# Delta-rule attention on one core: L leaves for DRAM before its diagonal is set, the leaf solver sets it, and two of four solution tiles are transposed

## The chip, the cores and the metric

The kernel runs on one core of one Trainium2 chip. The metric is the time of one execution on the device, in microseconds, taken as the median of several runs. Five engines work side by side, each on its own list of instructions: TensorE (PE; its weight loads are listed as PEld), VectorE (DVE), ScalarE (ACT), GpSimd (POOL) and SyncE (SP, which here only issues DMAs). They wait for one another through semaphores. All loops of the attention phase are unrolled or written out in a fixed order per engine, so each engine meets its work in exactly the order of the code.

## What is computed

A small hybrid network on x of 32 sequences x 256 tokens x 128 features: attention, a feed-forward block, a state-space block, and the feed-forward block again, each with a layer norm ahead of it and a residual sum behind it. The change touches the attention alone, a gated delta rule:

```python
k = k / jnp.maximum(jnp.linalg.norm(k, axis=-1, keepdims=True), 1e-12)
alpha = jax.nn.sigmoid(x @ Wa + ba); beta = jax.nn.sigmoid(x @ Wb + bb)
gate = jax.nn.sigmoid(x @ Wg + bg)
def step(S, ins):
    q_t, k_t, v_t, a_t, b_t, g_t = ins
    kkT = k_t[:, :, None] * k_t[:, None, :]
    trans = a_t[:, :, None] * (I - b_t[:, :, None] * kkT)
    vkT = v_t[:, :, None] * k_t[:, None, :]
    S = jnp.einsum('bij,bjk->bik', S, trans) + b_t[:, :, None] * vkT
    o = jnp.einsum('bc,bcd->bd', q_t, S) * g_t
    return (S, o)
```

The kernel doesn't step through the tokens. For each tile of 128 tokens it forms a triangular matrix L from the scaled products of the keys, inverts it, and gets the solution of the recurrence from the inverse (R) and the values by matmuls; a sequence is two tiles, and the second is corrected by what the first leaves in it.

## The kernel before

**Groups and halves.** The 64 tiles are 16 groups of four tiles (two sequences). The attention is a software pipeline of 19 halves (`in_order`, L413). In half h every engine works, in a fixed order, on up to five groups at once: `nxt` = group h+1 (layer norm), `b` = group h (keys, decays, and L), `s` = group h-1 (inverting the 16 x 16 leaves of L), `i` = group h-2 (merging the leaves into the inverse of a whole tile, levels 4, 5 and 6), `e` = group h-3 (solution, outputs, residual).

**The way of L.** VectorE writes L of group `b` into `LT` as its last work on that group in the half (`gated`, L1015, called at L1090: semaphore `LTraw_done`). GpSimd then sets the diagonal of the four tiles to 1 with an affine select over 128 x 512 (L585: `LT_done`); this is the last thing in GpSimd's half, behind the leaf steps of group `s`. SyncE copies the finished tiles to a scratch in DRAM (L490, `LT_out`), and reads back the 32 diagonal blocks of 16 x 16 as rows of a tile `leafV` (L501, `leaf_in`). TensorE later reads `LT` itself (L1482, L1531, L1599).

**The leaf.** In the next half GpSimd inverts the 32 blocks by substitution: 14 steps of two instructions each (L556 and L560, one after the other through the counter `leaf_step`). After the third step it takes the reciprocal key norms of group `b` in between (L579, `kinv_done`), for which it waits for VectorE's sum (L1050). VectorE waits for the last step, forms `leafR` = 2I - V (L1095, a two-input instruction on 32 x 256), and SyncE writes that to DRAM (L486, `R_out`) and reads it back spread over four tiles (L496, `R_in`); in the half after that VectorE transposes it (L1040) and the merging begins.

**GpSimd's half, in order:** xb = x + bias of the output projection for group `e` (L569, 128 x 512), the layer norm's variance and reciprocal root for `nxt` (L540, L543, waits for VectorE's mean and variance), three leaf steps, `kinv` (L579), eleven leaf steps, affine select (L585).

**VectorE's half, in order (what matters here):** statistics of `nxt`, keys of `b`, `shift` of `nxt` (L988, two inputs, waits for L543), L1040, values (L1043), key norms (L1048, L1050), correction of the second tiles (L1055, `v1_done`), L1065 (keys times `kinv`), decays (L1071), PT (L1015), L1083, L1005, L (L1015), `leafR` (L1095), og (L1102, waits for nothing but L1095 by then), L1108, the residual sum x (L1114, waits for TensorE's L1606).

**TensorE's half (what matters here):** L1500, L1508 (w0 = solution of the first tile of each sequence), L1515, L1522, L1531 (correction), L1482, then L1543: WT, the transposed solution of all four tiles, for which it waits for `v1_done`; L1489, L1553 (needs L1065), and so on to L1596, L1599, L1606 (output projection, needs og), L1611, L1615. For a first tile WT is the transpose of w0, and w0 stands in SBUF as `w0tok` from ScalarE's copy (L759).

**SyncE's half, in order:** write `leafR` out (L486), write L out (L490), read R back (L496), read the leaf blocks (L501). Each `wait_ge` on SyncE holds what stands behind it.

Of the kernel before, what the change touches and what calls it, by code (L numbers as in the profile page):

```python
# [12 lines left out]
P = 128  # L13
TILES = BATCH * SEQ // P
GROUP_TILES = 4
# [57 lines left out]
def build(nc, x_in, Wq, bq, Wk, bk, Wv, bv, Wa, ba, Wb, bb, Wg, bg, Wo, bo,  # L73
# [7 lines left out]
    with ctx:  # L81
# [204 lines left out]

        GROUPS = PAIRS * STREAMS
        TILE_LEAF = LEAF * P + LEAF
        LEAF_STEPS = 2 * (LEAF - 2)

        def group_at(n):

# [131 lines left out]
        def _(sp):  # L424
# [55 lines left out]

            def leaves_half(b, s, i, e, nxt):

                if s is not None:
                    n, k = s
                    sp.wait_ge(leaf_done, done(n))
                    sp.dma_start(dram_leaves(R_dram[k % 2]), leaf_grid(leafR[k % 2][:, :])).then_inc(R_out, 16)  # L486
                if b is not None:
                    n, k = b
                    sp.wait_ge(LT_done, done(n))
                    sp.dma_start(dram_tiles(LT_dram[k % 2]), tile4(LT[k][:, 0:GROUP])).then_inc(LT_out, 16)  # L490
                if s is not None:
                    n, k = s
                    sp.wait_ge(WT_mm, done(n - 2))
                    sp.wait_ge(T_done, done(n - 2))
                    sp.wait_ge(R_out, landed(n))
                    sp.dma_start(tile4(Rm[k % 2]), dram_tiles(R_dram[k % 2])).then_inc(R_in, 16)  # L496
                if b is not None:
                    n, k = b
                    sp.wait_ge(LT_out, landed(n))
                    sp.wait_ge(leaf_done, done(n - 2))  # L500
                    sp.dma_start(leaf_grid(leafV[k % 2][:, :]), dram_leaves(LT_dram[k % 2])).then_inc(leaf_in, 16)  # L501

            in_order(leaves_half)

# [25 lines left out]
        def _(pool):  # L530
# [14 lines left out]
            def leaf_steps(n, k, first, last):  # L545

                V = leaf_grid(leafV[k % 2][:, :])
                for s in range(first, last):
                    below = LEAF - 1 - s
                    prod = leaf_tmp[:, 0:s * below].rearrange("r (c t) -> r c t", t=below)  # L550
                    at = LEAF_STEPS * n + 2 * (s - 1)
                    if s == 1:
                        pool.wait_ge(leaf_in, landed(n))
                    if at > 0:
                        pool.wait_ge(leaf_step, at)
                    nc.gpsimd.tensor_tensor(prod, V[:, s:s + 1, s + 1:LEAF].broadcast_to([leaf_rows, s, below]),  # L556
                                            V[:, 0:s, s:s + 1].broadcast_to([leaf_rows, s, below]),
                                            ALU.mult).then_inc(leaf_step, 1)
                    pool.wait_ge(leaf_step, at + 1)
                    nc.gpsimd.tensor_tensor(V[:, 0:s, s + 1:LEAF], V[:, 0:s, s + 1:LEAF], prod,  # L560
                                            ALU.subtract).then_inc(leaf_step, 1)

            def attention_half(b, s, i, e, nxt):

                if e is not None:
                    n, k = e
                    pool.wait_ge(xb_done, done(n - 2))
                    pool.wait_ge(x_done, done(n - 2))
                    nc.gpsimd.tensor_tensor(tile4(xb[k % 2]), tile4(x_all[:, at_cols(n)]),  # L569
                                            bo_row[:, :].unsqueeze(1).broadcast_to([P, GROUP_TILES, P]),  # L570
                                            ALU.add).then_inc(xb_done, 1)
                if nxt is not None:
                    ln_rstd_of(*nxt)
                if s is not None:
                    leaf_steps(*s, 1, 4)
                if b is not None:
                    n, k = b
                    pool.wait_ge(kmax_done, done(n))
                    nc.gpsimd.tensor_tensor(kinv[k % 2], kss[k % 2], half_neg[:, 0:GROUP_TILES], ALU.pow).then_inc(kinv_done, 1)  # L579
                if s is not None:  # L580
                    leaf_steps(*s, 4, LEAF - 1)
                if b is not None:
                    n, k = b
                    pool.wait_ge(LTraw_done, done(n))
                    nc.gpsimd.affine_select(out=tile4(LT[k][:, 0:GROUP]), in_=tile4(LT[k][:, 0:GROUP]),  # L585
                                            compare_op=ALU.not_equal, fill=1.0, base=0,
                                            pattern=[[0, GROUP_TILES], [-1, P]], channel_multiplier=1).then_inc(LT_done, 1)

            ln_rstd_of(0, 0)
            pool.wait_ge(attn_in, 16 * ATTN_DMAS)  # L590
# [866 lines left out]
        def _(pe):  # L1457
# [35 lines left out]
            def attention_half(b, s, i, e, nxt):  # L1493
# [43 lines left out]
                    times_M(n, k, 4, Z4_mm)  # L1537
                if e is not None:
                    n, k = e
                    pe.wait_ge(v1_done, done(n))  # L1540
                    pe.wait_ge(og_done, done(n - 1))
                    for t in range(GROUP_TILES):
                        last = mm(end_bank[2][:, cols(t)], vtok[k % 2][:, cols(t)], Rm[k % 2][:, cols(t)], start=True, stop=True)  # L1543
                    last.then_inc(WT_mm, 1)
                if i is not None:
# [366 lines left out]
```

## Time and profile before

| what | us |
|---|---|
| median of 3 runs | 896.44 |
| lowest, highest | 891.09, 898.82 |
| the profiled execution's own time | 890.48 |
| span in its profile (first to last instruction) | 888.6 |
| busy in the span: PE, DVE, ACT, POOL | 783.3, 627.1, 537.4, 562.5 |

An engine's rows give the start and the duration of an instruction (or of several of a kind together, x4), and in brackets how long its engine sat idle before it and what ended that. The attention fills the span up to about 348 us; the rest is the two feed-forward blocks and the state-space block, which the change leaves as they are. TensorE's granted clock is given in tenths of full speed.

### The profile page before, as it was taken

What the parts mean: (1) busy time and instruction counts of PE and PEld (TensorE: products, weight loads), DVE (VectorE), ACT (ScalarE), POOL (GpSimd) and SP (SyncE); (2) the same over time, 40 slices, a digit from 0 to 9 for tenths busy, and PEclk for the clock granted to TensorE, in tenths of its full rate; (3) what the DMA queues carried; (4) which work ended last, traced back from release to release, by engine and by line L of the source; (5) the groups of instructions that cost most, each with busy time, mean ns of one, the idle gap of its engine ahead of it and who ended that gap; (6) DMA issues with size and microseconds to landing.
All of it is one profiled execution on the core that took longest, in us unless ns stands there. A gap on an engine that the chain in (4) does not pass through costs nothing. (4 is left out here: it accounts for less than half of the span.)

```text
span 888.6 us, 16307 instructions
## 1 busy us (share of the span) xinstructions
PE 783.3 (88%) x5274; PEld 557.7 (63%) x5274; DVE 627.1 (71%) x1740; ACT 537.4 (60%) x1036; POOL 562.5 (63%) x899
## 2 busy tenths in 40 slices
PE   1379999999999895999748999999999999959997
PEld 1268888888888773666534456555555555546665
DVE  1356778777778643888665868988787776537885
ACT  2224443344344324989645878888888787728885
POOL 0266566666766611887632488769778866757785
PEclk9859999999999899999956999999999999979999
DMA  7411211111121100000000000000000000000112
GB/s 215 110 27 31 51 28 28 41 42 27 28 54 28 28 14 1 1 1 0 2 0 7 0 2 7 3 1 1 8 1 1 8 1 1 1 0 25 47 48 72
DMA packets 57740, 22.07 MB, mean 25 GB/s; under 512 B 20960, under 2 KB 57312, under 8 KB 57664
## 3 DMA queue, kind: packets, MB, share of 16 engines
q1 hardware_dynamic: 57664, 21.13, 9.2%
q8 instruction: 38, 0.62, 0.3%
q14 instruction: 38, 0.31, 0.1%
HBM read 11.49 MB, written 9.63 MB: 24 GB/s over the span
## 5 line engine op out<-in xcount | busy, mean ns | idle before, releaser
L1352 DVE SCALAR_TENSOR_TENSOR arena<-bank,convw_sb,arena 128x510 f32<-128x510 f32 (+2 forms) x192 | 142.6, 745 | 37.3 <-ACT arena L876 32.5
L644 POOL TENSOR_TENSOR arena<-arena 128x768 f32<-128x768 f32 x64 | 115.0, 1817 | 12.9 <-ACT arena L903 12.9
L621 POOL TENSOR_TENSOR arena<-ff,arena 128x512 f16<-128x512 f32 x64 | 73.7, 1161 | 23.1 <-ACT arena L844 21.0
L556 POOL TENSOR_TENSOR leaf_tmp<-leafV 32x14 f32<-32x14 f32 (+6 forms) x224 | 56.2, 251 | 33.0 <-DMA leafV<-LT_dram 17.8
L741 ACT ACTIVATE xn<-x_all,shift,rstd 128x128 f32<-128x128 f32 x136 | 55.6, 480 | 33.3 <-DVE shift L988 33.2
L1734 PE MATMUL bank<-xnT,win_sb 128*128 128x512 f32 x128 | 72.5, 651 | 3.2 <-DVE arena L1352 3.2
L839 ACT ACTIVATE ff<-bank 128x512 f32<-128x512 f32 x96 | 56.3, 586 | 30.9 <-PE bank L1645 30.7
L540 POOL TENSOR_TENSOR var_eps<-mv,eps_cols 128x4 f32<-128x4 f32 x34 | 7.6, 223 | 105.0 <-DVE mv L981 86.5
L748 ACT ACTIVATE ff<-bank 128x256 f32<-128x256 f32 (+2 forms) x80 | 34.0, 425 | 66.0 <-PE bank L1489 37.5
L560 POOL TENSOR_TENSOR leafV<-leafV,leaf_tmp 32x14 f32<-32x14 f32 (+6 forms) x224 | 62.6, 279 | 17.5
L897 ACT ACTIVATE arena<-bank 128x384 f32<-128x384 f32 x128 | 60.1, 491 | 21.9 <-PE bank L1750 21.7
L1178 DVE SCALAR_TENSOR_TENSOR ff<-bank,ff 128x512 f32<-128x512 f32 x96 | 64.7, 684 | 10.0 <-ACT ff L839 9.4
L733 ACT ACTIVATE xnT<-bank 128x512 f32<-128x512 f32 x34 | 20.2, 596 | 77.8 <-PE bank L1476 77.8
L650 POOL TENSOR_TENSOR arena<-arena 128x512 f32<-128x512 f32 x32 | 40.3, 1272 | 38.2 <-DVE arena L1359 37.9
L1015 DVE SCALAR_TENSOR_TENSOR arena<-bank,arena 128x256 f32<-128x256 f32 (+1 forms) x128 | 44.6, 411 | 25.0 <-PE bank L1561 16.0
L876 ACT ACTIVATE arena<-bank,convb_sb,convw_sb 128x512 f32<-128x512 f32 x64 | 49.9, 779 | 12.0 <-PE bank L1734 12.0
L1761 PE MATMUL bank<-arena 128*64 128x256 f32 (+1 forms) x512 | 48.5, 332 | 1.7 <-DVE x_all L1224 1.2
L1476 PE MATMUL bank<-tab,xn 128*128 128x128 f32 x136 | 24.6, 311 | 27.8 <-issue 16.5
L1761 PEld LDWEIGHTS bank<-arena 128*64 128x64 f32 x512 | 31.8, 136 | 24.3 <-issue 13.7
L1644 PE MATMUL bank<-xh,gate 128*128 128x512 f16 x96 | 37.7, 393 | 8.6 <-DVE xl L1163 7.9
L1747 PE MATMUL bank<-never,ident 128*128 128x384 f16 x128 | 42.4, 331 | 0.6 <-ACT arena L897 0.6
L844 ACT ACTIVATE arena<-ff 128x512 f16<-128x512 f32 x64 | 39.8, 622 | 3.4 <-DVE ff L1178 3.4
(202 smaller groups left out, 2260.6 us busy)
## 6 DMA issues: line engine op xcount, KB each, us to landing
LT_dram<-arena SPq DMA_DIRECT2D x16, 256.0 KB, 2.4
ff<-R_dram SPq DMA_DIRECT2D x16, 256.0 KB, 2.9
out<-x_all SPq DMA_DIRECT2D x8, 512.0 KB, 3.2
x_all<-in_L_attn_a_x SPq DMA_DIRECT2D x7, 512.0 KB, 7.0
tab<-in_tables SPq DMA_DIRECT2D x1, 513.0 KB, 5.2
x_all<-in_L_attn_a_x SPq DMA_DIRECT2D x2, 256.0 KB, 3.1
R_dram<-tab SPq DMA_DIRECT2D x2, 256.0 KB, 2.7
leafV<-LT_dram SPq DMA_DIRECT2D x16, 32.0 KB, 2.6
```

The source lines that it names most:

```text
L556: nc.gpsimd.tensor_tensor(prod, V[:, s:s + 1, s + 1:LEAF].broadcast_to([leaf_rows, s, below]), V[:, 0:s, s:s + 1].broadcast_to([leaf_rows, ...
L560: nc.gpsimd.tensor_tensor(V[:, 0:s, s + 1:LEAF], V[:, 0:s, s + 1:LEAF], prod, ALU.subtract).then_inc(leaf_step, 1)
L621: nc.gpsimd.tensor_tensor(of_block(hl[u], j), hidT[u][:, j, :], of_block(hh[u], j), ALU.subtract).then_inc(hl_done[u], 1)
L644: nc.gpsimd.tensor_tensor(score[h], cb[g % 2], hgam[h], ALU.mult).then_inc(score_done, 1)
L741: last = nc.scalar.activation(xn[u][:, cols(t)], x_all[:, n % GROUPS * GROUP + t * P:n % GROUPS * GROUP + (t + 1) * P], ACT.Identity, scal ...
L839: nc.scalar.activation(silu_g[u][:, j, :], bank[u][(1, 3, 1)[j]][:, :], ACT.Silu, scale=DEQUANT).then_inc(silu_done[u], 1)
L876: nc.scalar.activation(xbc[r][b % 2], conv_bank[r % 2][:, :], ACT.Identity, scale=convw_sb[:, r, TAPS - 1:TAPS], bias=convb_sb[:, r:r + 1] ...
L897: nc.scalar.activation(hgam[h][:, batch * TRI:(batch + 1) * TRI], step_bank[batch][:, 0:TRI], ACT.Exp).then_inc(hgam_done, 1)
L1178: nc.vector.scalar_tensor_tensor(hidT[u][:, j, :], bank[u][(2, 0, 2)[j]][:, :], DEQUANT, silu_g[u][:, j, :], ALU.mult, ALU.mult).then_inc( ...
L1352: nc.vector.scalar_tensor_tensor(acc_of[:, :, s:SEQ], src_of[:, :, 0:SEQ - s], convw_sb[:, r, TAPS - 1 - s:TAPS - s], acc_of[:, :, s:SEQ], ...
L1734: mm(conv_bank[r % 2][:, :], win_sb[:, INNER + r * P:INNER + (r + 1) * P], xnT[b % XNT_SETS][:, :], start=True, stop=True).then_inc(conv_m ...
L1761: last = mm(y_bank[r][k * HEAD_DIM:(k + 1) * HEAD_DIM, batch * SEQ + c * P:(batch + 1) * SEQ], x_of[:, 2 * batch + c, h * HEAD_DIM:(h + 1) ...
```

## The change

L is written to DRAM as VectorE leaves it, without its diagonal, and this DMA is now the first in SyncE's half, waiting for `LTraw_done` and no longer for `LT_done`. The read of the leaf blocks moves ahead of the read of R. The leaf solver sets the diagonal of `leafV` itself with a strided memset, once per group (so there are 29 counted steps instead of 28). The affine select on `LT` remains, but a half later and in another place in GpSimd's order: between the reciprocal root of the layer norm and the first leaf step, behind a wait for the write to DRAM; the first leaf step waits for it. On TensorE the solution tiles 0 and 2 of a group become transposes of `w0tok` ahead of the wait for `v1_done`, and two of four matmuls of L1543 remain behind it.

```diff
-        LEAF_STEPS = 2 * (LEAF - 2)
+        LEAF_STEPS = 2 * (LEAF - 2) + 1
             def leaves_half(b, s, i, e, nxt):
 
+                if b is not None:
+                    n, k = b
+                    sp.wait_ge(LTraw_done, done(n))
+                    sp.dma_start(dram_tiles(LT_dram[k % 2]), tile4(LT[k][:, 0:GROUP])).then_inc(LT_out, 16)
                 if s is not None:
                     n, k = s
                     sp.wait_ge(leaf_done, done(n))
                     sp.dma_start(dram_leaves(R_dram[k % 2]), leaf_grid(leafR[k % 2][:, :])).then_inc(R_out, 16)
                 if b is not None:
                     n, k = b
-                    sp.wait_ge(LT_done, done(n))
-                    sp.dma_start(dram_tiles(LT_dram[k % 2]), tile4(LT[k][:, 0:GROUP])).then_inc(LT_out, 16)
+                    sp.wait_ge(LT_out, landed(n))
+                    sp.wait_ge(leaf_done, done(n - 2))
+                    sp.dma_start(leaf_grid(leafV[k % 2][:, :]), dram_leaves(LT_dram[k % 2])).then_inc(leaf_in, 16)
                 if s is not None:
                     ...
                     sp.dma_start(tile4(Rm[k % 2]), dram_tiles(R_dram[k % 2])).then_inc(R_in, 16)
-                if b is not None:
-                    n, k = b
-                    sp.wait_ge(LT_out, landed(n))
-                    sp.wait_ge(leaf_done, done(n - 2))
-                    sp.dma_start(leaf_grid(leafV[k % 2][:, :]), dram_leaves(LT_dram[k % 2])).then_inc(leaf_in, 16)
 ...
-                    at = LEAF_STEPS * n + 2 * (s - 1)
+                    at = LEAF_STEPS * n + 2 * (s - 1) + 1
                     if s == 1:
                         pool.wait_ge(leaf_in, landed(n))
-                    if at > 0:
-                        pool.wait_ge(leaf_step, at)
+                        pool.wait_ge(LT_done, done(n))
+                        if n > 0:
+                            pool.wait_ge(leaf_step, at - 1)
+                        nc.gpsimd.memset(leafV[k % 2][:, 0:LEAF * LEAF:LEAF + 1], 1.0).then_inc(leaf_step, 1)
+                    pool.wait_ge(leaf_step, at)
 ...
                 if nxt is not None:
                     ln_rstd_of(*nxt)
                 if s is not None:
+                    n, k = s
+                    pool.wait_ge(LTraw_done, done(n))
+                    pool.wait_ge(LT_out, landed(n))
+                    nc.gpsimd.affine_select(out=tile4(LT[k][:, 0:GROUP]), in_=tile4(LT[k][:, 0:GROUP]),
+                                            compare_op=ALU.not_equal, fill=1.0, base=0,
+                                            pattern=[[0, GROUP_TILES], [-1, P]], channel_multiplier=1).then_inc(LT_done, 1)
                     leaf_steps(*s, 1, 4)
                 ...
                 if s is not None:
                     leaf_steps(*s, 4, LEAF - 1)
-                if b is not None:
-                    n, k = b
-                    pool.wait_ge(LTraw_done, done(n))
-                    nc.gpsimd.affine_select(out=tile4(LT[k][:, 0:GROUP]), in_=tile4(LT[k][:, 0:GROUP]),
-                                            compare_op=ALU.not_equal, fill=1.0, base=0,
-                                            pattern=[[0, GROUP_TILES], [-1, P]], channel_multiplier=1).then_inc(LT_done, 1)
 ...
                 if e is not None:
                     n, k = e
+                    pe.wait_ge(og_done, done(n - 1))
+                    for t in range(BATCHES):
+                        nc.tensor.transpose(end_bank[2][:, cols(2 * t)], w0tok[k % 2][:, cols(t)], ident)
                     pe.wait_ge(v1_done, done(n))
-                    pe.wait_ge(og_done, done(n - 1))
-                    for t in range(GROUP_TILES):
+                    for t in range(1, GROUP_TILES, 2):
                         last = mm(end_bank[2][:, cols(t)], vtok[k % 2][:, cols(t)], Rm[k % 2][:, cols(t)], start=True, stop=True)
```

## Rows read from the trace of the kernel before

**Rows 1.** Busy time per engine (and instructions), clock, DMA, of twelve steady halves
```profile
87.27:296.02 208.75, 202.66 (x1537) 176.40 (x1536) 164.62 (x481) 88.11 (x192) 139.52 (x397) 1.00 0.15 35
```

**Rows 2.** Timeline of SyncE's DMA issues: start, duration, line, tiles
```profile
87.27 0.32 SPq L486 DMA_DIRECT2D R_dram<-leafR  x1
...
279.31 0.48 SPq L490 DMA_DIRECT2D LT_dram<-arena  x1
...
281.74 0.32 SPq L501 DMA_DIRECT2D leafV<-LT_dram  x1
...
296.02 0.32 SPq L486 DMA_DIRECT2D R_dram<-leafR  x1
```

**Rows 3.** Timeline of GpSimd in the half from 279 to 296
```profile
283.05 1.02 POOL L543 TENSOR_TENSOR rstd<-var_eps,half_neg 128x4 f32<-128x4 f32 x1
284.12 0.20 POOL L556 TENSOR_TENSOR leaf_tmp<-leafV 32x14 f32<-32x14 f32 x1
...
286.41 1.01 POOL L579 TENSOR_TENSOR arena<-arena,half_neg 128x4 f32<-128x4 f32 x1 [0.55 <-DVE arena L1050]
...
295.09 0.63 POOL L585 TENSOR_SCALAR_AFFINE_SELECT arena<-arena 128x512 f32<-128x512 f32 x1
295.69 1.45 POOL L569 TENSOR_TENSOR arena<-x_all,bo_row 128x512 f32<-128x512 f32 x1
```

**Rows 4.** Timeline of VectorE in the same half, and L written just before it
```profile
275.67 1.39 DVE L1015 SCALAR_TENSOR_TENSOR arena<-bank,arena 128x256 f32<-128x256 f32 x4
...
284.18 0.17 DVE L988 SCALAR_TENSOR_TENSOR shift<-mv,rstd 128x4 f32<-128x4 f32 x1
284.27 0.70 DVE L1040 STREAM_TRANSPOSE ff<-ff 128x512 f32<-128x512 f32 x1
...
295.16 0.83 DVE L1095 SCALAR_TENSOR_TENSOR leafR<-leafV,tab 32x256 f32<-32x256 f32 x1 [1.01 <-POOL leafV L560]
295.92 0.67 DVE L1102 TENSOR_TENSOR arena<-bank,arena 128x512 f32<-128x512 f32 x1
```

**Rows 5.** Timeline of TensorE in the same half
```profile
279.61 1.16 PE L1606 MATMUL bank<-wo_sb,arena 128*128 128x128 f32 x8
...
286.71 1.16 PE L1543 MATMUL bank<-ff,arena 128*128 128x128 f32 x8 [0.32 <-DVE arena L1055]
287.70 1.00 PE L1489 MATMUL bank<-ff 128*128 128x64 f32 x8
288.54 0.60 PE L1553 MATMUL bank<-tab,arena 128*128 128x128 f32 x4
...
296.70 1.16 PE L1606 MATMUL bank<-wo_sb,arena 128*128 128x128 f32 x8
```

**Rows 6.** GpSimd waiting for leaf blocks: total, times, longest (100 to 300); early half
```profile
POOL leaf_tmp L556 <- DMA leafV<-LT_dram: 8.5, 9, 1.3
...
75.95 0.20 POOL L556 TENSOR_TENSOR leaf_tmp<-leafV 32x14 f32<-32x14 f32 x1 [2.14 <-DMA leafV<-LT_dram]
```

**Rows 7.** L1095's and L1248's shortest, median, longest (ns); timelines of VectorE and GpSimd
```profile
L1095 DVE SCALAR_TENSOR_TENSOR leafR<-leafV,tab x16: 392/830/849, 52.0 to 314.3; 32x256 f32<-32x256 f32 x16
...
314.28 0.39 DVE L1095 SCALAR_TENSOR_TENSOR leafR<-leafV,tab 32x256 f32<-32x256 f32 x1
319.77 1.26 POOL L569 TENSOR_TENSOR arena<-x_all,bo_row 128x512 f32<-128x512 f32 x1 [5.46 <-DVE x_all L1114]
...
L1248 DVE SCALAR_TENSOR_TENSOR dt_nabs<-dt_z x4: 224/578/1768, 450.0 to 629.6; 128x64 f32<-128x64 f32 x4
...
551.66 1.27 POOL L691 TENSOR_TENSOR arena<-arena 128x512 f32<-128x512 f32 x1 [0.74 <-ACT arena L892]
552.08 0.93 DVE L1248 SCALAR_TENSOR_TENSOR dt_nabs<-dt_z 128x64 f32<-128x64 f32 x1
```

**Rows 8.** DMAs from issue to landing, sixteen each: L486 above, L496 below
```profile
DMA to landing us min/median/max: 1.7/1.7/3.5
...
DMA to landing us min/median/max: 2.7/2.9/3.7
```

## Prediction

> **What bounds the kernel now.** I read the busy times by stretch first, then the timelines of one steady half engine by engine, then the waits. In twelve steady halves, from the issue of one R at 87.27 to that of the twelfth after it at 296.02 [rows 2], TensorE is busy 202.66 of 208.75 us and GpSimd 139.52 [rows 1]. That looks like a kernel bound by TensorE, and a change that takes matmuls from it should pay. The timelines say otherwise: a half takes 208.75 / 12 = 17.40 us, and a chain that crosses GpSimd, VectorE and TensorE is about as long. I follow it from og (VectorE, L1102) round to the next og, with the rows of the half from 279 to 296.
>
> - og to the output projection: og takes 0.67, and I allow 0.05 for the hand-over (L1095 starts 0.03 after the leaf's end): 0.72. In this half L1606 comes 0.78 after og's start, because the matmuls ahead of it are just done then [rows 4, 5].
> - L1606 at 279.61 to the end of the reciprocal root, 283.05 + 1.02 = 284.07: 4.46 (residual, statistics, variance lie between) [rows 3, 5].
> - from there to `kinv` at 286.41: 2.34. GpSimd has done its first three leaf steps by 285.86 and waits 0.55 for VectorE, whose path is shift, L1040, values, norms [rows 3, 4].
> - `kinv` to the end of the leaf, marked by the select that follows at 295.09: 8.68, to which 0.04 belong that the select starts ahead of the last step's end: 8.72 [rows 3].
> - leaf end (295.13) to og at 295.92: 0.79, for L1095 lies between [rows 4].
>
> Sum 0.72 + 4.46 + 2.34 + 8.72 + 0.79 = 17.03. TensorE's own circle, L1606 to L1606, is 296.70 - 279.61 = 17.09 with 0.32 of it waiting for `v1_done` at L1543 [rows 5]. So two chains of 17.0 to 17.1 run side by side, and the 0.3 to 0.4 by which the mean half is longer is a third thing: GpSimd waiting for the leaf blocks from DRAM, 8.5 us in nine halves, 1.3 at most [rows 6]. What such a wait has beyond the 0.55 above lengthens the half.
>
> **Part by part. The DMA of L.** It goes out when L is written, 275.67 + 1.39 = 277.06, and no longer at 279.31: 2.2 us earlier [rows 2, 4]. The blocks were asked for 2.43 after that issue (281.74) and stood ready by 284.12 at the latest, without a wait [rows 2, 3]; the slowest came 1.3 late. All of them now land before the reciprocal root is done. This removes the wait: 12 x (17.40 - 17.03) = 4.4 us. The read of R stands behind the read of the blocks on SyncE, but that one is ready as soon as R is written out, 1.7 before R's own read may start [rows 8]: nothing.
>
> **The select, moved.** It costs GpSimd 0.63 [rows 3] wherever it stands; it has 4 us of idle per half. What counts is its neighbour. It will start as the root ends, at 284.07, and `shift` (L988) starts 0.11 later with two inputs in SBUF [rows 3, 4]. L1095 is such an instruction too: 0.39 alone, 0.83 in the median, and in the half shown the select runs beside its start, 295.09 to 295.72; L1095 ends 0.27 after that [rows 4, 7]. L1248, 0.22 at the shortest, took 0.93 beside a GpSimd instruction that ended at 552.93, and ended 0.08 after it [rows 7]. So a VectorE instruction with two SBUF inputs waits out a GpSimd instruction that is under way. `shift` then ends at 284.70 + 0.06 = 284.76, not 284.35: VectorE's path to `kinv` is 0.41 longer. GpSimd's own: select to 284.70, memset and its wait at most like one leaf instruction, 1.74 / 6 = 0.29 (from 284.12 to 285.86 there are six), then 1.74: 286.73 [rows 3]. VectorE's 286.82 decides: +0.41. Bounds: +0.32 if `shift` is not held, +0.41 if it is.
>
> **What the select leaves behind.** The instruction behind the last leaf step is now xb (L569), and it is that which L1095 meets. xb is 1.26 long by itself, the select 0.63 [rows 3, 7]. If L1095 waits for all of it, og comes 0.63 later. Lower bound: L1095 gets in first and takes 0.39, a gain of 0.44. I take +0.63, since L1248 waited to the end of a GpSimd instruction of 1.27 that adds or multiplies 128 x 512 as xb does, and since xb today starts 0.03 before the select's end in spite of its own two waits, so it will not be late at the door [rows 3, 7].
>
> The Trainium skill, "SBUF — State Buffer", section "Who interferes with whom", says that a VectorE instruction with two SBUF inputs contends with a GpSimd instruction that reads SBUF and not with one that only writes it, and that whichever issues first holds the shared port for its whole instruction. By that rule the memset holds nobody and xb holds L1095 for its full length, as in the sum; without the rule the wait behind xb could be anything between the bounds above. The trace agrees for the select (0.83 against 0.39).
>
> **The transposes.** Four matmuls of L1543 take 0.99 (286.71 to 287.70), so two take 0.50; four transposes take at most 0.60 [rows 5], two about 0.3, in the 0.32 in which TensorE waits for `v1_done` anyway. TensorE's circle falls to about 16.6. In the steady halves that is worth nothing while the other chain is longer; it buys slack ahead of og. In the last three halves, where no leaf is left, it should show: about 0.7 in all (two halves by up to 0.5, less what the late `shift` takes).
>
> **The sum.** New half: 17.03 + 0.41 + 0.63 = 18.07, against 17.40: 12 x 0.67 = +8.0. Ahead of 87.27 the early L lets the leaf start up to 1 us sooner (GpSimd waits 2.14 there, at 75.95 [rows 6]), of which VectorE's norms let through some 0.4, and xb takes 0.63: +0.2. End -0.7. Together +7.5 us, so 890.48 + 7.5 = 898.0 on the profiled execution's own time. This lies 6 us below the median shown, 896.44; by the median the sum is 903.9. The runs spread from 891.09 to 898.82, and the waits for DRAM are part of what can differ between them; the new half holds none. I take 900, nearer to the first.
>
> **Rivals.** *L1095 is not held longer than today* (+0 in place of +0.63): half 17.44, +0.5 in the steady halves, -0.4 at the start, -0.7 at the end: 890 to 896. For it: nothing but that no row has these two together.
>
> *No lock bites* (faster): half 17.03 - 0.44 + 0.32 = 16.91, 12 x -0.49 = -5.9, start -0.8, end -0.7: 883 by the profiled time, 889 by the median. Against it are L1095's own rows.
>
> *R comes late* (slower): L1095 ends at leaf end + 0.86 + 0.63 = 1.49, R goes out, lands 1.7 later, is read back, 2.9 more [rows 8]: 6.1. L1040 wants it at leaf end + 1.42 + 0.72 + 4.46 + 0.65 = 7.25 (L1040 starts 0.20 after the root today, 0.41 later then). Slack 1.15. At the longest landing of R's write, 3.5, the slack is gone by 0.65, and each 0.65 per half is 7.8 us: 908. It decides from 2.9 on. For it: the write of R now shares SyncE's queue with the blocks' read; against: L's 256 KB no longer follow right behind R.
>
> **How the numbers follow.** Changes of under 1% (9 us) can hardly be told from none here. Forecast (both waits, half near 18.07): 0.62, of which 0.10 lies over 1% above the time before, since on the median's base the sum ends at 904 and a half of 18.2 is enough. L1095 as today: 0.12, nearly all within 1%. No lock: 0.08, three quarters of it faster by over 1%. R late: 0.18, slower. That gives faster 0.08, same 0.64, slower 0.28. The range runs from the no-lock case on the median's base, 889, to R late, 908; the forecast's own is 896 to 905.
>
> **What would show it.** Right: L1095 near 1.46 and ending about 0.27 after xb; `shift` near 0.6 in the steady halves; issues of L486 about 18.1 apart; no GpSimd wait on `leafV` beyond the first halves; TensorE waiting for og at L1606 by about 1 us. Wrong: L1095 at 0.4 with a half under 17 (the lock), or VectorE waiting for R at L1040 (R late). Halves of 17.4 with both waits seen would mean that the chain above isn't the one that sets the beat.

## The result and the profile after

The kernel after takes 899.71 us in the median of 20 runs (896.9 to 907.74), the kernel before 896.4 us in as many (888.04 to 900.73). The ratio is 1.0047, with a 95% interval of 1.0024 to 1.0069: 0.5% slower, inside the 1% that was called no change, and near the predicted 900. The two profiled executions are further apart, 890.48 and 897.85 us; their spans differ by 7.4, and this is where the 7.4 lie:

| stretch | before | after | difference | predicted |
|---|---|---|---|---|
| start to the third issue of R | 87.27 | 86.58 | -0.69 | +0.2 |
| twelve steady halves | 208.75 | 217.56 | +8.81 | +8.0 |
| from there to the end of the attention | 52.84 | 52.26 | -0.58 | -0.7 |
| the rest of the program | 539.74 | 539.60 | -0.14 | 0 |

The twelve steady halves of after, against [rows 1] (a stretch, its length, busy time and instructions of PE, PEld, DVE, ACT and POOL, granted clock, DMA):

```profile
86.58:304.14 217.56, 203.08 (x1512) 174.00 (x1512) 177.08 (x481) 88.10 (x192) 139.31 (x408) 1.00 0.14 34
```

A half now takes 217.56 / 12 = 18.13 us (18.07 was predicted). TensorE and GpSimd are about as busy as before; VectorE is busy 12.5 us longer with the same 481 instructions. That is time in which its instructions stand and are held. The timelines of one half show which. GpSimd, against [rows 3]:

```profile
271.97 1.02 POOL L543 TENSOR_TENSOR rstd<-var_eps,half_neg 128x4 f32<-128x4 f32 x1
272.96 0.64 POOL L581 TENSOR_SCALAR_AFFINE_SELECT arena<-arena 128x512 f32<-128x512 f32 x1
273.71 0.12 POOL L557 MEMSET leafV<- 32x16 f32 x1
273.91 0.20 POOL L559 TENSOR_TENSOR leaf_tmp<-leafV 32x14 f32<-32x14 f32 x1
...
275.40 0.25 POOL L563 TENSOR_TENSOR leafV<-leafV,leaf_tmp 32x36 f32<-32x36 f32 x1
275.76 1.02 POOL L588 TENSOR_TENSOR arena<-arena,half_neg 128x4 f32<-128x4 f32 x1
...
284.28 0.21 POOL L563 TENSOR_TENSOR leafV<-leafV,leaf_tmp 32x14 f32<-32x14 f32 x1
284.46 1.26 POOL L572 TENSOR_TENSOR arena<-x_all,bo_row 128x512 f32<-128x512 f32 x1
```

The memset starts without any idle time before it: the leaf blocks are there. Behind the last leaf step stands xb (now L572), where the select stood. VectorE beside it, against [rows 4]:

```profile
273.09 0.52 DVE L991 SCALAR_TENSOR_TENSOR shift<-mv,rstd 128x4 f32<-128x4 f32 x1
273.54 0.70 DVE L1043 STREAM_TRANSPOSE ff<-ff 128x512 f32<-128x512 f32 x1
...
275.44 0.25 DVE L1053 TENSOR_SCALAR arena<-arena 128x4 f32<-128x4 f32 x1
...
284.53 1.47 DVE L1098 SCALAR_TENSOR_TENSOR leafR<-leafV,tab 32x256 f32<-32x256 f32 x1 [1.26 <-POOL leafV L563]
285.92 0.67 DVE L1105 TENSOR_TENSOR arena<-bank,arena 128x512 f32<-128x512 f32 x1
```

`shift` takes 0.52 and ends at 273.61, as the select does (273.60). `leafR` (now L1098) takes 1.47 and ends at 286.00, 0.28 after the end of xb at 285.72. A third instruction is a little longer than before: L1053, the last step of the key norms, for which `kinv` waits, takes 0.25 where it took 0.17 in the half of [rows 4] (L1050 there). It ends at 275.69, 0.04 after the leaf step beside it on GpSimd. TensorE, against [rows 5]:

```profile
268.53 1.16 PE L1611 MATMUL bank<-wo_sb,arena 128*128 128x128 f32 x8 [0.76 <-DVE arena L1105]
...
275.23 0.39 PE L1545 MATMUL bank<-tab,arena 128*128 128x128 f32 x2
276.06 0.71 PE L1548 MATMUL bank<-ff,arena 128*128 128x128 f32 x4 [0.44 <-DVE arena L1058]
276.61 1.00 PE L1492 MATMUL bank<-ff 128*128 128x64 f32 x8
...
286.65 1.16 PE L1611 MATMUL bank<-wo_sb,arena 128*128 128x128 f32 x8 [0.76 <-DVE arena L1105]
```

With these rows the prediction's chain can be walked again: output projection at 268.53 to the end of the root at 272.99, 4.46; to `kinv` at 275.76, 2.77 (2.34 before); to the end of the leaf at 284.49, 8.73; to og at 285.92, 1.43 (0.79 before); to the output projection at 286.65, 0.73. Sum 18.12, which is the distance of the two projections. So the chain closes, and TensorE is the one that waits in it. Its waits from 100 to 300 (who waited for whom: us in total, times, longest):

```profile
PE bank L1611 <- DVE arena L1105: 8.4, 11, 0.8
PE bank L1548 <- DVE arena L1058: 4.8, 11, 0.4
```

No line of that view has GpSimd waiting for `leafV`, where before there were nine such waits [rows 6], and none has VectorE waiting for R.

### The profile page after: what moved, and what is told of

Same layout as the page of the kernel before. It is cut to its first block and busy times, and to the rows that moved or that the text cites. A ratio compares the mean times of both kernels' runs of the same rounds, so it can differ in the third digit from the quotient of the medians.

```text
span 896.0 us, 16260 instructions
## 1 busy us (share of the span) xinstructions
PE 784.6 (88%) x5242; PEld 555.2 (62%) x5242; DVE 639.8 (71%) x1740; ACT 537.3 (60%) x1036; POOL 562.6 (63%) x915
```

## The experiments

Three numbers are given of each kernel: the usual steady half (the distance of two issues of R), the mean duration of `leafR` or `shift` between 90 and 300, and the time (median, lowest and highest of its runs, then the median of the kernel before that ran beside it, their ratio and its 95% interval). Edits are shown against the kernel after, unless the text says otherwise. The theory to be tested is the prediction's: two VectorE instructions with two SBUF inputs are held by a GpSimd instruction that runs beside them, 0.63 and 0.41 per half, and the early L gives back about 0.37.

**leafR without its neighbour.** xb is made to wait until `leafR` is done:

```diff
                     pool.wait_ge(x_done, done(n - 2))
+                    if n + 1 < GROUPS:
+                        pool.wait_ge(leaf_done, done(n + 1))
                     nc.gpsimd.tensor_tensor(tile4(xb[k % 2]), ...
```

> The changed kernel, with one wait more: GpSimd starts xb only when VectorE's leafR is done, so the two can't overlap; xb then falls into the 4.1 us in which GpSimd waits for the mean anyway. Theory (leafR is held for all of xb, and that lies on the chain that sets the half): leafR takes 0.40 instead of 1.47, the half falls from 18.12 to 17.05, and the time by some 13 us to about 886. Rival (the half is set by something else, say the read of R, and leafR only fills a gap): leafR falls as well but the half stays above 17.8 and the time within 3 us of the changed kernel's.

Measured: 891.83 us (887.99 to 896.46) against 897.06, ratio 0.9952, interval 0.9924 to 0.998. `leafR` falls to its own length (VectorE's groups from 90 to 300: count, busy us, mean ns, idle time before them):

```profile
L1100 DVE SCALAR_TENSOR_TENSOR leafR<-leafV,tab 32x256 f32<-32x256 f32 x12 | 5.0, 413 | 15.1 <-POOL leafV L563 15.1
```

The half is 17.28 to 17.30 but for two, of 17.38 and 18.30, where 17.05 was expected, and the time is 6 us above the 886 expected: the cause is the right one, but of the 1.06 that `leafR` got shorter the half shows only 0.84. Something else came to be the bound 0.2 above the chain through the leaf. It is a chain through `kinv`. GpSimd's timeline of this kernel:

```profile
251.71 1.02 POOL L590 TENSOR_TENSOR arena<-arena,half_neg 128x4 f32<-128x4 f32 x1 [1.12 <-DVE arena L1055]
...
268.99 1.02 POOL L590 TENSOR_TENSOR arena<-arena,half_neg 128x4 f32<-128x4 f32 x1
```

VectorE's, in the half of 18.30, to which the first of these two lines belongs:

```profile
249.54 0.71 DVE L1045 STREAM_TRANSPOSE ff<-ff 128x512 f32<-128x512 f32 x1 [1.00 <-DMA ff<-R_dram]
```

And TensorE's:

```profile
253.56 0.66 PE L1560 MATMUL bank<-tab,arena 128*128 128x128 f32 x4
...
261.76 1.16 PE L1613 MATMUL bank<-wo_sb,arena 128*128 128x128 f32 x8
```

R came 1.00 late there, which is why GpSimd waits 1.12; what follows that `kinv` isn't touched by it. From `kinv`, by way of VectorE's product of the keys with it (L1070), to the matmul that needs it, 1.85; from there TensorE runs through its list to the output projection without waiting, 8.20; to the end of the root (266.22) 4.46; to `kinv` 2.77. Sum 17.28. The last term holds the delay of the select.

**shift without its neighbour.** The select goes ahead of the layer norm, into GpSimd's idle time behind xb:

```diff
-                if nxt is not None:
-                    ln_rstd_of(*nxt)
                 if s is not None:
                     n, k = s
                     pool.wait_ge(LTraw_done, done(n))
                     ...
+                if nxt is not None:
+                    ln_rstd_of(*nxt)
+                if s is not None:
                     leaf_steps(*s, 1, 4)
```

> The changed kernel, with the select on L moved ahead of the layer norm's two instructions on GpSimd, into the wait for the mean. Theory (the select holds shift, and with it the norms and kinv): shift takes 0.16 instead of 0.52, kinv starts 2.34 after the root's end instead of 2.77, the half falls to 17.7 and the time by about 5 us to 894. Rival (the select costs by its own 0.64 on GpSimd ahead of the leaf): kinv comes 0.64 sooner, half 17.5. Rival (hidden): half 18.1.

Measured: 896.74 us (890.94 to 903.57), ratio 1.0014, interval 0.9976 to 1.0053; half 17.62 to 17.66 but for one of 17.86. VectorE's group of `shift`, as above:

```profile
L992 DVE SCALAR_TENSOR_TENSOR shift<-mv,rstd 128x4 f32<-128x4 f32 x12 | 1.8, 153 | 0.0
```

`shift` is at its own length and `kinv` starts 2.32 after the root's end (251.76 to 254.08), not 2.77. The half is 0.48 shorter, 0.45 of it ahead of `kinv`: 0.37 are `shift`, and 0.08 the last step of the key norms, which is back at 0.17. The prediction's 0.41 had the first too large and left out the second. Not all of this is the hold: with the select ahead of the leaf steps GpSimd itself was done with the third step only at 275.65, and by that alone `kinv` could start no earlier than 2.63 after the root's end (in a half of the kernel before in which GpSimd was late, it starts 0.03 ahead of that step's end). So the select's own length would have cost 0.31 of the 0.45 without any hold; the edit takes out both and doesn't tell them apart.

**Both,** the two edits above together:

```diff
+                    if n + 1 < GROUPS:
+                        pool.wait_ge(leaf_done, done(n + 1))
                     nc.gpsimd.tensor_tensor(tile4(xb[k % 2]), ...
...
-                if nxt is not None:
-                    ln_rstd_of(*nxt)
                 if s is not None:
                     ...
+                if nxt is not None:
+                    ln_rstd_of(*nxt)
+                if s is not None:
                     leaf_steps(*s, 1, 4)
```

> Both edits together: xb waits for leafR, the select stands between xb and the layer norm. Theory: the two savings add up, 18.12 - 1.06 - 0.43 = 16.63, which is where TensorE's own circle of about 16.6 begins to hold: half 16.7, about 880, faster than the kernel before by over 1%. Rival (TensorE or the DMAs of R set a floor of 17.0 or more): half 17.0 to 17.2, about 886.

Measured: 884.55 us (881.44 to 892.89), ratio 0.9896, interval 0.9851 to 0.9941; half 16.82 to 16.85 but for two of 16.96 and 17.00; the time is 4.5 above the 880 expected. This is 1.0% faster than the kernel before, and 1.7% in the medians than the kernel after. The new order was worth something after all, once its two collisions are out; but `leafR` is held in the kernel before as well (0.83), and that kernel with this hold alone removed was not run. The half is not the 16.7 expected, for the chain through `kinv` remains: 17.28 less the 0.45 between 2.77 and 2.32. GpSimd's timeline:

```profile
254.41 1.27 POOL L574 TENSOR_TENSOR arena<-x_all,bo_row 128x512 f32<-128x512 f32 x1 [0.62 <-DVE leafR L1101]
255.63 0.65 POOL L581 TENSOR_SCALAR_AFFINE_SELECT arena<-arena 128x512 f32<-128x512 f32 x1
258.29 0.20 POOL L540 TENSOR_TENSOR var_eps<-mv,eps_cols 128x4 f32<-128x4 f32 x1 [2.02 <-DVE mv L987]
...
261.90 1.01 POOL L591 TENSOR_TENSOR arena<-arena,half_neg 128x4 f32<-128x4 f32 x1 [0.43 <-DVE arena L1056]
```

VectorE's product of the keys with `kinv`, and TensorE's matmuls beside it:

```profile
262.94 0.74 DVE L1071 TENSOR_TENSOR arena<-arena 128x512 f32<-128x512 f32 x1 [0.47 <-POOL arena L591]
```

```profile
262.75 1.00 PE L1495 MATMUL bank<-ff 128*128 128x64 f32 x8
263.74 0.66 PE L1561 MATMUL bank<-tab,arena 128*128 128x128 f32 x4
```

L1561 starts 0.06 after the end of that product and 0.99 after the start of the eight matmuls ahead of it; in [rows 5] the same two (L1489, L1553) lie 0.84 apart. So TensorE waits for `kinv` here, though no idle time shows it.

GpSimd waits 0.62 ahead of xb and still has 2.02 of idle time left behind the select: both edits are paid from time in which it had nothing to do.

**Where the port changes hands.** If a GpSimd instruction holds one of VectorE for its own length only, xb cut into two halves of 128 x 256 should hold `leafR` for one of them:

```diff
-                    nc.gpsimd.tensor_tensor(tile4(xb[k % 2]), ..., ALU.add).then_inc(xb_done, 1)
+                    for w in range(2):
+                        last = nc.gpsimd.tensor_tensor(tile4(xb[k % 2])[:, 2 * w:2 * w + 2, :], ..., ALU.add)
+                    last.then_inc(xb_done, 1)
```

> The changed kernel, with xb as two instructions of half the size (128 x 256, some 0.65 each) and nothing else changed. Theory (the port is held for one instruction and handed over between two): leafR waits for the first half alone, 0.85 to 0.90, half 17.5, time about 892. Rival (any reading by GpSimd slows VectorE for as long as it lasts): leafR stays near 1.5, half 18.1 or more, time as changed kernel.

Measured: 907.29 us (898.84 to 908.98), ratio 1.0107, interval 1.0052 to 1.0163; half 18.25 to 18.28. Of the 7.6 us by which the median lies above after the halves explain 1.6; the rest lies behind the attention (below). The theory of one instruction falls. GpSimd's timeline, the two halves of xb in one row:

```profile
267.76 1.40 POOL L573 TENSOR_TENSOR arena<-x_all,bo_row 128x256 f32<-128x256 f32 x2
```

And VectorE's beside it:

```profile
267.83 1.61 DVE L1099 SCALAR_TENSOR_TENSOR leafR<-leafV,tab 32x256 f32<-32x256 f32 x1 [1.26 <-POOL leafV L563]
```

`leafR` is held over both halves: it ends at 269.44, 0.28 after the second. Next, a wait between the halves that is already fulfilled:

```diff
                     for w in range(2):
+                        if w == 1:
+                            pool.wait_ge(xb_done, done(n - 2))
+                            pool.wait_ge(x_done, done(n - 2))
                         last = nc.gpsimd.tensor_tensor(...)
```

> xb in two instructions again, with a wait between them on semaphores that have long been reached. Theory A (GpSimd gives the port up between two instructions only when something stands between them, and a wait does, as it stood ahead of xb in the kernel before): leafR 0.85 to 0.95, half 17.5. Theory B (it gives the port up only when the next instruction has to wait for the first one's end): leafR stays at 1.6, half 18.26.

Measured: 908.26 us in one run, `leafR` 1564 ns in the mean, half 18.21 to 18.25 but for one of 17.53. In ten halves of eleven a wait that doesn't stop GpSimd changes nothing. Then a wait that does, for the end of the first half:

```diff
+                        if w == 0:
+                            last.then_inc(xb_half, 1)
+                            pool.wait_ge(xb_half, n + 1)
```

> xb in two instructions, the second waiting for a semaphore that the first raises at its end. Both theories: leafR 0.85 to 0.95, since GpSimd has a gap of about 0.08 between the two; half 17.5. If leafR stays at 1.6, the order of the two engines' turns isn't settled by such gaps at all.

Measured: 904.0 us in one run; `leafR` 934 ns, half 17.52 to 17.56 (apart from one of 19.15, in which R came 1.61 late). Now it gets in between the halves, and it is the second half of xb that is put off (1.60 for the two, 1.40 above). GpSimd's timeline:

```profile
279.57 1.60 POOL L574 TENSOR_TENSOR arena<-x_all,bo_row 128x256 f32<-128x256 f32 x2
```

And VectorE's beside it:

```profile
279.64 0.94 DVE L1103 SCALAR_TENSOR_TENSOR leafR<-leafV,tab 32x256 f32<-32x256 f32 x1 [1.22 <-POOL leafV L564]
```

Last, the raise of the semaphore without the wait:

```diff
+                        if w == 0:
+                            last.then_inc(xb_half, 1)
```

> The kernel after with xb as two instructions of 128x256; the first raises a semaphore of its own at its end, and nobody waits for it (in the split whose second half waited for that semaphore leafR took 934 ns and the half 17.54; in the splits without the raise 1564 to 1609 ns and 18.24 to 18.26). Theory W (GpSimd gives the port up only where its next instruction has to wait for the end of the one before): leafR stays near 1.6 us, the half near 18.25, the time near 898 to 908. Theory R (an instruction that raises a semaphore gives the port up at its end, as the select did ahead of xb in the kernel before): leafR near 0.9 us, the half near 17.5, and the wait was not needed. If W, what let leafR in between select and xb in the kernel before is the change of operation or something this run does not show.

Measured: 905.38 us in one run; half 18.21 to 18.24 but for one of 17.53. VectorE's timeline, `leafR` in two halves that follow one another:

```profile
248.78 1.62 DVE L1102 SCALAR_TENSOR_TENSOR leafR<-leafV,tab 32x256 f32<-32x256 f32 x1 [1.23 <-POOL leafV L564]
...
267.02 0.92 DVE L1102 SCALAR_TENSOR_TENSOR leafR<-leafV,tab 32x256 f32<-32x256 f32 x1 [1.23 <-POOL leafV L564]
```

So the wait does it, the raise doesn't; yet in one half of eleven here (the second line), and in one of eleven with the fulfilled waits, `leafR` got in without it (0.92), and so it did in the plain split, at the last xb that it met there (323.97, behind the stretch from 90 to 300). What tips it there stays open. Nor does a wait explain the kernel before, where `leafR` got in between the select and xb although xb's waits were long fulfilled. There the next instruction was of another operation, and the kernel with the early select has that pair the other way round: `leafR`, 1.48 there, ended 0.28 after xb (264.00) though the select stood right behind it. A change of operation may be a second opening; it was not tried by itself.

**The transposes alone,** in the kernel before:

```diff
+                    pe.wait_ge(og_done, done(n - 1))
+                    for t in range(BATCHES):
+                        nc.tensor.transpose(end_bank[2][:, cols(2 * t)], w0tok[k % 2][:, cols(t)], ident)
                     pe.wait_ge(v1_done, done(n))
-                    pe.wait_ge(og_done, done(n - 1))
-                    for t in range(GROUP_TILES):
+                    for t in range(1, GROUP_TILES, 2):
```

> The kernel before, with the two transposed solution tiles alone. Theory (TensorE has slack in a steady half, because the chain through the leaf is as long): halves of 17.4 on average as before; about 1 us less in the last three halves, where no leaf is left; time 1 to 2 us below before. Rival (TensorE bounds): half 16.9, time 6 us below.

Measured: 900.88 us (894.02 to 904.67) against 897.53, ratio 1.0032, interval 1.0 to 1.0063. No gain, where 1 to 2 us were expected. The twelve steady halves run from 16.99 to 18.87 and are 17.86 in the mean, not 17.4, since what is late comes from DRAM: GpSimd waits 12.2 us for leaf blocks in nine waits, VectorE 3.8 for R in three. In one profile this hides whatever the transposes are worth; the next two kernels have no such waits, or hardly any.

**The kernel after without them:**

```diff
-                    pe.wait_ge(og_done, done(n - 1))
-                    for t in range(BATCHES):
-                        nc.tensor.transpose(end_bank[2][:, cols(2 * t)], w0tok[k % 2][:, cols(t)], ident)
                     pe.wait_ge(v1_done, done(n))
-                    for t in range(1, GROUP_TILES, 2):
+                    pe.wait_ge(og_done, done(n - 1))
+                    for t in range(GROUP_TILES):
```

> The changed kernel, with four matmuls for the solution tiles as before. Theory: the half stays at 18.12, TensorE waits less for og (0.3 instead of 0.76), the end is 1 us longer: +1 us against the changed kernel. Rival (the transposes bring gains in the steady halves): half 18.5.

Measured: 904.2 us (904.01 to 906.58), ratio 1.0089, interval 1.0056 to 1.0121. The half is the 18.12 of the kernel after. TensorE waits 5.8 us in eleven waits for og (0.53 each, where 0.3 was expected) where after waits 8.4: the matmuls that the transposes saved were spent waiting. The 4.5 us by which the median is above after are not in the halves but behind them (below).

**Both collisions out, without the transposes:** the two edits of the kernel with both, and the four matmuls of WT as in the diff just above, whose core is

```diff
-                    for t in range(1, GROUP_TILES, 2):
+                    for t in range(GROUP_TILES):
```

> xb waits for leafR and the select stands ahead of the layer norm, but the solution tiles are four matmuls as before. Theory: without the two holds TensorE's circle of 17.09 bounds the half: 17.1 against 16.7 with the transposes, so about 5 us slower than with them. Rival: the leaf's chain still bounds, the same half with and without.

Measured: 892.59 us (887.65 to 895.53), ratio 0.995, interval 0.992 to 0.9981; half 17.06 to 17.08 in most, as expected (of the two others, 17.33 and 18.44, R came 1.27 late in the longer). Against 16.83 with them, the transposes are worth 0.24 per half as soon as the other chain is out of the way.

**The kernels before and after, each profiled a second time.** Nothing is changed in them.

> The kernel before, unchanged, for a second trace. Theory: each half is 17.03 plus what GpSimd's wait for leaf blocks has beyond 0.55, so halves of 17.0 to 17.8 in another mixture than in the first trace, and if those waits are what differs between its runs, a higher time goes with a higher sum of them. Rival: the halves are as in the first trace and the difference of the times lies after the attention.

> The changed kernel, unchanged, for a second trace. Theory (its half holds no wait for DRAM): halves of 18.12 again, to 0.02, and any difference of its time from the first trace lies ahead of or behind the steady halves. Rival: halves that vary by 0.1 or more, as in the two traces of the kernel before.

Measured: 899.68 and 897.25 us. The halves of after are 18.06 to 18.11 but for one of 18.16: close to the first time (18.11 to 18.20), though not to the 0.02 expected. Those of before run from 17.07 to 18.74. GpSimd's waits for leaf blocks sum to 8.8 us in ten, against 8.5 in nine, so they aren't what sets the two profiles of before 9.2 us apart. In the longest half of before R comes late, VectorE's transpose waits 1.52 for it and TensorE behind that 1.06, and the granted clock of the stretches that follow is lower (columns as in the first view):

```profile
199.00:201.00 2.00, 0.94 (x9) 0.74 (x8) 1.32 (x3) 1.29 (x4) 0.86 (x4) 1.00 0.00 0
201.00:203.00 2.00, 1.42 (x10) 1.28 (x10) 1.50 (x5) 0.00 (x0) 1.65 (x4) 0.89 0.00 0
203.00:205.00 2.00, 2.00 (x12) 2.00 (x11) 2.00 (x4) 0.60 (x1) 1.61 (x6) 0.50 0.00 0
205.00:207.00 2.00, 2.00 (x13) 1.92 (x13) 0.43 (x2) 0.98 (x2) 1.58 (x6) 0.76 0.00 0
207.00:209.00 2.00, 2.00 (x17) 1.92 (x16) 1.44 (x5) 0.00 (x0) 1.55 (x6) 1.00 0.00 0
```

TensorE was busy 0.94 of 2 us, then the clock went to 0.50, the lower of its two levels (1.2 of 2.4 GHz), and was at 1.00 again from 207 on; that half and the next are 18.74 and 18.59. From L1543 to L1553 TensorE takes 3.12 there (202.14 to 205.26) and 1.83 in [rows 5]. A late R didn't always bring that: in the three kernels above that keep the order of after and have one (xb waits; the split with its own wait; both, without transposes) the granted clock stayed at 1.00 around it, and in the split the half of 19.15 is longer than the others by the wait of 1.61 alone.

### Behind the attention

Some kernels above take longer than their halves explain. The profiled executions say where; the rest of the program is a part that no edit touches (us; the last column is the mean granted clock of the rest):

| kernel | last issue of R | end of the attention | rest of the program | clock there |
|---|---|---|---|---|
| before | 314.70 | 348.86 | 539.74 | 0.94 |
| before, second profile | 317.30 | 354.96 | 542.84 | 0.93 |
| after | 323.64 | 356.40 | 539.60 | 0.93 |
| after, second profile | 323.15 | 356.17 | 539.33 | 0.93 |
| xb waits | 314.59 | 348.06 | 539.74 | 0.93 |
| early select | 318.50 | 351.71 | 539.59 | 0.93 |
| both | 305.80 | 338.74 | 542.66 | 0.93 |
| xb split | 324.92 | 356.88 | 548.52 | 0.91 |
| split, fulfilled wait | 324.43 | 356.76 | 549.64 | 0.91 |
| split, own wait | 317.04 | 353.81 | 547.89 | 0.91 |
| split, raise only | 323.99 | 360.74 | 542.36 | 0.92 |
| transposes alone | 319.63 | 354.32 | 547.98 | 0.91 |
| after without transposes | 323.98 | 360.34 | 541.96 | 0.93 |
| both, without transposes | 309.76 | 343.59 | 546.41 | 0.92 |

The rest takes 539 to 550 us, at a clock of 0.92 to 0.94 where it takes up to 547 and of 0.91 where it takes more. The stretch between the last R and the end of the attention does the same on a small scale, 32.0 to 34.2 us at a clock of 1.00 and 34.7 to 37.7 at 0.83 to 0.86. The row of that stretch in the kernel after (columns as in the first view):

```profile
323.64:356.40 32.76, 25.85 (x183) 20.66 (x181) 12.09 (x28) 13.32 (x26) 1.27 (x1) 1.00 0.04 10
```

The same stretch in the split with the raise:

```profile
323.99:360.74 36.75, 29.84 (x183) 23.72 (x181) 12.09 (x28) 13.31 (x26) 1.42 (x2) 0.83 0.03 8
```

The rest of the program in the kernel after:

```profile
356.40:896.00 539.60, 493.39 (x3208) 308.05 (x3208) 399.54 (x1076) 405.49 (x756) 374.31 (x360) 0.93 0.04 10
```

And in the split with the fulfilled wait:

```profile
356.76:906.40 549.64, 503.03 (x3208) 313.21 (x3208) 399.22 (x1076) 405.80 (x756) 373.75 (x360) 0.91 0.03 10
```

The instructions are the same, 3208 on TensorE, and VectorE, ScalarE and GpSimd are as busy; TensorE alone is busy 9.6 us longer, at the lower clock, and the stretch is 10.0 longer. So an execution's time carries up to 10 us that the attention didn't cause directly. Whether the moment at which the attention ends decides about it, or chance, stays open: after twice had a short rest, but one profile of each kernel is no count.

## Why the prediction was right, step by step

**The two collisions: right for `leafR`, right in sum for `shift`.** `leafR` 1.47 (1.46 was predicted) with an end 0.28 after xb (0.27); `shift` 0.52 (near 0.6); `kinv` +0.43 (+0.41), leaf end to og +0.64 (+0.63); the half 18.13 (18.07). Taking each neighbour away brought the instructions back to 413 and 153 ns, and the half fell. Of the 0.43 ahead of `kinv`, though, `shift` is 0.35 and the last step of the key norms, which the sum left out, 0.08; two small errors offset one another. And GpSimd's own path with the select in it was nearly as long, as the prediction's lower bound of +0.32 said (0.31 longer than with the early select), so the holds cost 0.14 beyond what the select costs by its own length.

The Trainium skill, "SBUF — State Buffer", section "Summary: rules for kernel authors", says that where VectorE has two SBUF inputs and the GpSimd instruction reads SBUF, the second one to issue blocks fully until the first finishes. The trace agrees for xb (1.47 behind 1.26), and the splits go beyond the rule: `leafR` stayed blocked over two instructions in a row (1.61 behind 1.40), and was let in at the end of the first when the second had to wait for that end (0.94).

**The early L: right in mechanism, near in size.** The waits for leaf blocks are gone in all steady halves. With both collisions and the transposes out, the half is 17.07, so the waits were worth 17.40 - 17.07 = 0.33 per half or 4.0 us, against 4.4. By the second profile of before, 17.57 per half, it is 5.9 us, of which 3.2 lie in the two halves of the late R.

**R doesn't come late: right for this kernel.** The slack of 1.15 was enough; neither profile of after has a wait for R in a steady half. Three kernels with shorter halves had one each, of 1.00 (xb waits), 1.27 (both, without transposes) and 1.61 (split, own wait), where the read of R went out 2.5 to 3.8 after its write was issued (1.8 in after). So what the rival describes does happen, in one half of such a kernel.

**The transposes: right while the leaf's chain bounds, wrong about what lies below it.** TensorE waits 0.76 for og (about 1 was predicted), and without the transposes the half is the same. At the end of the attention they brought the 0.7 predicted: 31.12 us from the third-last output projection (L1606 at 317.74, L1611 at 325.98) to the end before, 30.42 after. The two kernels with both edits, which differ in the transposes alone, have the same two numbers: 31.13 without them (312.46 to 343.59) and 30.42 with them (308.32 to 338.74). But the step "TensorE's circle falls to about 16.6" gave no bound for the half: with both delays gone the half is 16.83, because the matmuls behind `kinv` wait for GpSimd, and the transposes lie ahead of that point. TensorE's circle of 17.09 runs through its wait for `v1_done` at L1543 and gets shorter there; the chain through `kinv` doesn't. VectorE's product of the keys with `kinv`, in the half of [rows 3, 5]:

```profile
287.45 0.74 DVE L1065 TENSOR_TENSOR arena<-arena 128x512 f32<-128x512 f32 x1 [0.47 <-POOL arena L579]
```

From `kinv` to the end of this product it takes 1.78, about 0.06 to hand over, and then 8.16 + 4.46 + 2.34: 16.80, only 0.3 below the circle, and it was not added up. It didn't touch the forecast, since the leaf's chain was longer by 0.84; it is why two expectations were missed by 0.13 and 0.24.

**The start: wrong in sign, by 0.9.** It was counted from one half alone, [rows 6]. The first R goes out at 51.42 instead of 52.93, because in the first half with a leaf GpSimd waits 1.17 for its blocks instead of 2.94; and in the half after that `leafR` meets xb only in part (0.63). Of the gain of 1.5, 0.84 are lost again in the second half behind that issue, where the full collision begins.

**The base: right number, by luck in part.** The sum, 898.0 on the profiled time, was met by the profiled time of after, 897.85. The median moved by 3.3 only, and 900 was right because the first profile of before was one of its fastest executions: two of the 20 runs of before were shorter than its 890.48. To the end of the attention the first profiles of before and after are 7.5 apart, the second ones 1.2 (354.96 and 356.17), so how much slower the change is depends on the execution of before that it is set against. The reason given, that before's runs spread by their waits for DRAM and after's would not, is a small part of it: of the 9.2 us between the spans of before's two profiles, 2.6 lie in the halves up to the last R (317.30 - 314.70), 3.5 between that and the end of the attention, where the clock was 0.86, and 3.1 in the rest. After's halves are steady as said, and its runs still spread over 10.8 us, before's over 12.7.

## What to carry to other kernels

Before an instruction is moved, look who its old and its new neighbours on the other engine are: moving a select of 0.63 put an addition of 1.26 beside a two-input VectorE instruction on the longest chain, and that cost more than the earlier transfer of L brought. Where GpSimd has idle time, let it wait there for the VectorE instruction it would hold; one wait and one order of lines turned 0.5% slower into 1.0% faster. When a forecast rests on a stage, add up every chain in it, those that cross two engines too, and read the experiment from that stage, as the rest of the program moved by more than the change.

## What the runs showed of the hardware

- A VectorE instruction with two SBUF inputs that finds GpSimd at work can be held over two GpSimd instructions that follow one another (1.61 us over 2 x 0.70). It got in between them when the second had to wait for the first one's end (0.94), and without that in 2 halves of 33 (three kernels, eleven halves each; 0.92).
- A fulfilled wait and the raise of a semaphore made no opening in the other halves (1.62 and 1.62).
- VectorE's short L1053, with one SBUF input (128 x 4), took 0.25 beside a GpSimd leaf step and ended 0.04 after it; with the early select, where GpSimd was idle beside it, it took 0.17.
- A late R could cost more than its wait: 1.52 on VectorE, then some us at a granted clock of 0.50 on TensorE. Late by 1.00 to 1.61 in three other kernels, it left the clock at 1.00.
- Parts of the program that weren't changed took 539 to 550 us with the granted clock (0.94 to 0.91), which is more than the change was worth.
